# Attention stage of a small transformer tower: stacking, row sums and part of the row maxima issued at other places

**Profile.** How to read it: one execution, slowest core, us unless ns; L and a number is a source line. 1 busy time by engine, 2 the same in 40 slices (tenths; PEclk the granted TensorE clock), 3 DMA queues, 4 the chain that set the end, 5 groups by cost and what they waited for, 6 DMA issues and landing times. The chain is left out here.

```text
span 1845.1 us, 28981 instructions
## 1 busy us (share of the span) xinstructions
PE 1695.0 (92%) x10362; PEld 1097.4 (59%) x10362; DVE 1035.2 (56%) x2275; ACT 854.3 (46%) x1883; POOL 426.5 (23%) x437
## 2 busy tenths in 40 slices
PE   4789899999999999999999779888699999999998
PEld 2234344453544444535444268887599999999994
DVE  4676577766777777677778236765422332223215
ACT  1165466565665665666656522333233433333331
POOL 3265321212222212122221122211202220222020
PEclk9699899999999998999999988998699999999998
DMA  2555555545444555454454300000312210222004
GB/s 56 69 80 78 70 48 53 52 45 45 43 43 49 48 53 50 47 45 43 42 50 37 14 14 1 1 1 1 106 32 65 64 46 18 64 64 57 8 1 137
DMA packets 78192, 84.92 MB, mean 46 GB/s; under 512 B 26258, under 2 KB 51220, under 8 KB 78068
## 3 DMA queue, kind: packets, MB, share of 16 engines
q1 hardware_dynamic: 74996, 77.01, 32.5%
q0 software_dynamic: 3072, 6.30, 1.6%
HBM read 31.75 MB, written 6.29 MB: 21 GB/s over the span
## 5 line engine op out<-in xcount | busy, mean ns | idle before, releaser
L621 ACT ACTIVATE prob<-score_ps 128x512 f32<-128x512 f32 (+3 forms) x1152 | 509.1, 493 | 364.6 <-PE score_ps L786 360.4
L688 DVE TENSOR_REDUCE maxima<-max_ps 128x1 f32<-128x512 f32 (+3 forms) x912 | 552.7, 652 | 199.9 <-PE max_ps L769 173.2
L764 PE MATMUL max_ps<-ks,qs 96*128 96x512 bf16 (+3 forms) x1152 | 364.4, 341 | 36.2 <-DVE maxima L688 23.6
L786 PE MATMUL score_ps<-qs,ks 98*128 98x512 bf16 (+3 forms) x1152 | 365.4, 337 | 6.3 <-DMA qs<-shift_row 3.2
L573 POOL TENSOR_SCALAR_AFFINE_SELECT prob<-prob 128x512 f32<-128x512 f32 x192 | 126.5, 659 | 668.4 <-ACT prob L621 668.3
L1639 PE MATMUL z_ps<-pj,act_h 128*128 128x192 f32 x1536 | 278.2, 326 | 0.0
L1406 ACT ACTIVATE act_h<-fc_ps,fcb 128x512 f32<-128x512 f32 x192 | 131.9, 687 | 312.7 <-PE fc_ps L1626 312.6
L786 PEld LDWEIGHTS score_ps<-qs,ks 98*128 98x128 bf16 x1152 | 103.6, 99 | 271.3 <-ACT prob L621 170.9
L1639 PEld LDWEIGHTS z_ps<-pj,act_h 128*128 128x128 f32 x1536 | 256.3, 189 | 12.7
L804 PE MATMUL o_ps<-prob,v 128*17 128x512 f32 (+3 forms) x2304 | 247.4, 502 | 8.6 <-POOL prob L573 8.0
L1626 PE MATMUL fc_ps<-x1T,fc_high 128*128 128x512 f32 x576 | 223.1, 442 | 5.2 <-DVE fc_low L1485 5.2
(11 more groups left out here) (179 smaller groups left out, 1823.6 us busy)
## 6 DMA issues: line engine op xcount, KB each, us to landing
qs<-part SPq DMA_DIRECT2D x144, 128.0 KB, 5.2
ks<-part SPq DMA_DIRECT2D x144, 128.0 KB, 5.7
pj<-in_pj_w SPq DMA_DIRECT2D x16, 576.0 KB, 5.6
rsum_b<-rsum_row SPq DMA_DIRECT2D x192, 32.0 KB
fc_raw<-in_fc_w SPq DMA_DIRECT2D x16, 384.0 KB, 3.6
fc_raw<-in_fc_w SPq DMA_DIRECT2D x32, 192.0 KB, 3.7
out_rows<-nrm SPq DMA_DIRECT2D x16, 384.0 KB, 3.1
qs<-shift_row SPq DMA_DIRECT2D x96, 4.0 KB
```

The costliest lines, as they stand in the source:

```text
L621: act.activation(prob[:, w["before"].get("BLOCK", 0) % PROBS, w["h"], c:HALF], score_ps[:, w["before"].get("SCORE", 0) % SCORE_BANKS, c:HALF],
L688: dve.tensor_reduce(maxima[:, w["t"], w["h"]:w["h"] + heads, w["c"]:w["c"] + 1].rearrange("p h c -> p (h c)"), max_ps[:, n % MAX_BANKS, 0: ...
L764: ins = pe.matmul(max_ps[:, n % MAX_BANKS, keys * i:keys * (i + 1)], qs[0:STACK, w["g"], w["h"] + i, P * w["t"]:P * (w["t"] + 1)], ks[0:ST ...
L786: pe.matmul(score_ps[:, w["before"].get("SCORE", 0) % SCORE_BANKS, c:HALF], ks[:, w["g"], w["h"], P * w["kt"]:P * (w["kt"] + 1)], qs[:, w[ ...
```

**Starting point.**

| what | value |
|---|---|
| time, median of 3 (lowest to highest) | 1840.36 us (1840.01 to 1843.66) |
| the profiled execution: its time / its span | 1846.88 us / 1845.1 us |
| mean granted TensorE clock over the span | 0.946 |
| PE busy in the span | 1695.0 us (92%) |
| MAX products waiting for VectorE's maxima, 100 to 1040 us | 22.2 us, 27 times, longest 4.2 |
| value products waiting for GpSimd's mask, 100 to 1040 us | 6.9 us, 11 times, longest 1.5 |
| granted clock in the seven 20 us stretches from 200, 330, 450, 570, 690, 820 and 940 us | 0.66, 0.83, 0.83, 0.83, 0.74, 0.83, 0.83 |

**Task.**

```python
h = take(weight, tokens)                        # B=8 sequences, N=1024 tokens, D=192
h = h + attn(layernorm(h))                      # 12 heads of 16, causal softmax
h = h + ffn(layernorm(h))                       # channel attention, global norms, top-2 of 8 experts

def attn(x):
    q, k, v = heads(x @ Wq.T), heads(x @ Wk.T), heads(x @ Wv.T)
    scores = where(causal, q @ k.T * 16 ** -0.5, -inf)
    return merge(softmax(scores) @ v) @ Wo.T

def channel_attn(x):                            # heads over channels: 16 x 16 scores
    q, k, v = split(x @ W1 + b1)
    return (softmax(q.T @ k / sqrt(N)) @ v.T).T @ W2 + b2
```

**Change tried.** The six STACK pairs of a unit, issued before in slots 13 to 15 of first halves (three) and 1 to 9 of second halves (three), all stand in second halves, in slots 8 to 18. Of the next unit's maxima only the first 8 jobs stand in first halves; the last three of the first half's and its NEGATE move to the second half, whose list is then 32 jobs long, one for each score product. NORM, RECIP, BACK and the second-half SPREAD stand earlier; SUMS of first halves stands one slot later. The transfers of SHIFT become a job of their own, SHIFT_ROW. SUMS and BACK use 8 partitions for each head with 64 values each, and no longer 32 with 16 each; SPREAD stays at four transfers. In the channel stage the four weights get a semaphore each, and the first to be issued is the one that the first product needs.

```diff
+EARLY = 8
+def maxima_by_half(o, maxi):
+    if maxi is None:
+        return [], []
+    jobs = [*max_jobs(o, maxi, 0, 1), *max_jobs(o, maxi, 1, 1)]
+    return jobs[:EARLY], jobs[EARLY:]
...
 def step(o, g, maxi, prep, next_ln, outs, turns):
+    maxima_of = maxima_by_half(o, maxi)
...
         if half == 0:
             if prep is not None:
                 side += [(0, "QK", dict(g=prep, half=0)), (4, "PART", dict(g=prep, half=0)),
-                         (8, "QK", dict(g=prep, half=1)), (12, "PART", dict(g=prep, half=1)),
-                         *((13 + s, "STACK", dict(g=prep, s=s)) for s in range(3))]
+                         (8, "QK", dict(g=prep, half=1)), (12, "PART", dict(g=prep, half=1))]
             if g > 0 or outs:
-                side += [(6, "SUMS", dict(g=(g - 1) % G, half=1)), (15, "RECIP", {}), (15, "BACK", {}),
-                         (9, "NORM", dict(g=(g - 1) % G, half=0))]
-            side.append((5, "SHIFT", dict(g=g, half=1)))
+                side += [(7, "SUMS", dict(g=(g - 1) % G, half=1)), (15, "RECIP", {}), (15, "BACK", {}),
+                         (5, "NORM", dict(g=(g - 1) % G, half=0))]
+            side += [(5, "SHIFT", dict(g=g, half=1)), (7, "SHIFT_ROW", dict(g=g, half=1))]
...
         else:
-            side += [(6, "SUMS", dict(g=g, half=0)), (25, "RECIP", {}), (25, "BACK", {}), (30, "SPREAD", {})]
+            side += [(6, "SUMS", dict(g=g, half=0)), (20, "RECIP", {}), (20, "BACK", {}), (27, "SPREAD", {})]
             if g > 0 or outs:
-                side += [(3, "SPREAD", {}), (22, "NORM", dict(g=(g - 1) % G, half=1))]
+                side += [(3, "SPREAD", {}), (14, "NORM", dict(g=(g - 1) % G, half=1))]
             if maxi is not None:
-                side.append((2, "SHIFT", dict(g=maxi, half=0)))
+                side += [(9, "SHIFT", dict(g=maxi, half=0)), (9, "SHIFT_ROW", dict(g=maxi, half=0))]
             if prep is not None:
                 side.append((28 if g == 1 else 4, "VALUES", dict(g=prep)))
-                side += [(1 + 4 * (s - 3), "STACK", dict(g=prep, s=s)) for s in range(3, SLOTS)]
+                side += [(8 + 2 * s, "STACK", dict(g=prep, s=s)) for s in range(SLOTS)]
...
-        maxima = list(max_jobs(o, maxi, half, 1)) if maxi is not None else []
+        maxima = maxima_of[half]
...
-            sums = sb("sums", [P, HALF // 32], f32)
-            rsum = sb("rsum", [P, HALF // 32], f32)
+            sums = sb("sums", [8 * GROUP, HALF // 8], f32)
+            rsum = sb("rsum", [8 * GROUP, HALF // 8], f32)
...
-                        if kind == "SHIFT":
-                            sp.wait_ge(prep_drained, before("prep", w, 1, 2))
+                        if kind == "SHIFT_ROW":
+                            sp.wait_ge(prep_drained, before("prep", w, 1, 1))
...
-            weights_in = sem("weights2_in")
+            wk_in, wq_in, wvT_in, w2_in = (sem(f"{name}_in") for name in ("wk2", "wq2", "wvT2", "w2"))
...
-                for dst, src in ((wq_sb, wq2), (wk_sb, wk2), (wvT_sb, wvT2), (w2_sb, w2)):
-                    sp.dma_start(dst[:, :, :], src).then_inc(weights_in, 16)
+                sp.dma_start(wk_sb[:, :, :], wk2).then_inc(wk_in, 16)
+                sp.dma_start(wq_sb[:, :, :], wq2).then_inc(wq_in, 16)
+                sp.dma_start(w2_sb[:, :, :], w2).then_inc(w2_in, 16)
+                sp.dma_start(wvT_sb[:, :, :], wvT2).then_inc(wvT_in, 16)
...
                         if kind == "MIX":
-                            pe.wait_ge(weights_in, 16 * 4)
+                            pe.wait_ge(wk_in, 16)
...
                         if kind == "SCORES":
+                            pe.wait_ge(wq_in, 16)
```

More of the change, by code:

```diff
@@ L240, in head_order @@
     o.add("SHIFT", g=0, half=0)
+    o.add("SHIFT_ROW", g=0, half=0)
     return o
@@ L496, in work @@
                             wait(sp, rsum_done, before("RECIP", w))
-                            sp.dma_start(sums[:, :], on[DH:P:32, w["g"], half_of(w)].rearrange("p (j e) -> p j e", j=32)).then_inc(sums_in, 16)
+                            sp.dma_start(sums[:, :], on[DH:P:32, w["g"], half_of(w)].rearrange("p (j e) -> p j e", j=8)).then_inc(sums_in, 16)
                         if kind == "BACK":
@@ L501, in work @@
                             wait(sp, sums_spread, before("SPREAD", w, 16 * GROUP))
-                            sp.dma_start(rsum_row[:, :].rearrange("p (j e) -> p j e", j=32), rsum[:, :]).then_inc(rsum_back, 16)
+                            sp.dma_start(rsum_row[:, :].rearrange("p (j e) -> p j e", j=8), rsum[:, :]).then_inc(rsum_back, 16)
                         if kind == "SPREAD":
@@ L1128, in work @@
                         if kind == "UNITE":
+                            pe.wait_ge(wvT_in, 16)
                             pe.wait_ge(chain_out, before("UNITE", w, 4, 4))
@@ L1156, in work @@
                                 pe.wait_ge(rows_out_dve, before("ROWS", w, 1, 2))
+                            pe.wait_ge(w2_in, 16)
                             pe.wait_ge(out_out, before("OUT", w, 1, 1))
```

**After the run.** The edit saved 1.5% of the run time.

The changed kernel takes 1809.03 us, median of 4 runs (1807.24 to 1810.73), beside 1840.18 us for the kernel before. The medians lie 31 us apart. The ratio, which compares runs taken in turns and so is not quite the quotient of the medians, is 0.985, with a 95% interval of 0.9815 to 0.9886: about 1.5% faster. The profiled executions lie 39.6 us apart in span (1845.1 and 1805.5 us), more than the medians, because the profiled one of the kernel before took 1846.88 us, 6.7 us over its median.

A forecast was written before the change was run, and what follows sets the result against it. TensorE was taken to bound the attention stage; -12 idle, -18 clock, -5.5 channel stage, -1 tail and +6 new waits sum to -30.5 us, so about 1810 us, range 1794 to 1842.

The forecast's parts named there:

- The mechanism: Ends of batches 1 to 7: late sums hold VectorE at NORM, TensorE idles 21.8 us, then half clock costs 29 us.
- the clock's share of the gain: Ends of batches 1 to 7: 18 of the 29 us lost to the lowered TensorE clock come back.
- The queue: SyncE's queue at a batch end: BACK, issued at 560.11 behind six stacking transfers, let SPREAD go only at 566.50.
- 12 us of idle: Ends of batches 1 to 7: 12 of TensorE's 21.8 us of idle come back; the mask's 0.7 us waits stay.
- 6 us of new waits: Whole kernel: 6 us set against the gains for waits that the change itself brings.
- near its limit in a second half: Second halves: VectorE has 30 maxima of about 0.62 us while TensorE passes in some 20 us.
- The strongest way to the other side: Stacking lands 2 us late or NORM stalls VectorE, 20 units: 40 us, about 1860 us; chance of slower 0.15.
- The channel stage: Channel stage start: first product some 7 us earlier, next one waits for its own weights; 5.5 us gained.
- The tail: Tail: smaller descriptors' count of SUMS and BACK gives perhaps 1 us.

**Why the prediction was right, and where its terms were off.**

**The forecast held, in part by luck.** 1810 us had been forecast, in a range of 1794 to 1842, and 1809.03 us were measured beside 1840.18. The mechanism was right, but the exact number is luck: by the two traces, which lie 39.6 us apart, the clock's share of the gain was put some 10 us too low, and the medians, 31 us apart, lie nearer to the forecast because the profiled execution of the kernel before took 6.7 us more than its median.

**The main cause.** In the kernel before, six stacking transfers stood in SyncE's queue ahead of the transfer that brings the inverted row sums back (BACK). The sums came late to VectorE's NORM, VectorE stood, TensorE stood for VectorE's maxima at the end of each batch, and TensorE's clock then fell to half, for some 7 us at five of the seven ends and for 10 and 14 us at the other two. The number that shows it: with the stacking transfers moved, and nothing else, the ratio is 0.992 (0.9891 to 0.995), about half of the full change's gain (0.985), and TensorE's waits for the maxima fall from 22.2 to 6.2 us. In the traces that part alone makes batches 2 to 7 shorter by some 22 us, the full change by 26.8. With everything changed but the stacking transfers, the ratio is 1.0298. The earlier places of NORM, RECIP and BACK, the separate job for the shifted rows and the new layout of the row sums were not tried alone, so the rest of the gain is not divided among them.

**The queue.** The prediction read from BACK's 6.4 us between its issue and SPREAD's that it was waiting behind the stacking. That was right: 2.03 us with nothing ahead in the kernel after. The Trainium skill says on its page "DMA: Bandwidth & Descriptors", in "Queues, rings and completion order", that each DMA engine takes the descriptors of one issuing engine in ring order. The traces agree: from BACK's issue to SPREAD's it is 2.03 us with no stacking ahead, 6.39 us behind six stacking transfers and 7.10 us behind twelve.

**The share of idle time and clock.** Of the ends of seven batches, 12 us of idle and 18 us of clock were forecast, less 6 us of new waits, 24 us in all. The six batches from 2 to 7 alone gave 26.8 us, 8.2 of them idle time net of new waits and 18.6 clock. Up to the start of batch 2, TensorE's busy time fell by another 9.8 us and its idle time rose by 2.0. So the idle time, 6 us net, came out as forecast, and the clock's 18 us was the term too small: 18.6 us in the six batches alone and 28.4 us over both stretches. The new waits exist, the largest of them 6.2 us for the layer norm. The prediction also took VectorE to be near its limit in a second half, which TensorE was said to pass in some 20 us. In the kernel after it takes 24 to 28 us there from the first score product to the next unit's first, so VectorE had more room.

**That the clock follows the waits.** This was assumed from the order of events and then tested. Memsets on VectorE that bring TensorE's waits for the maxima from 2.0 to 13.3 us raised the time from 0.985 to 0.9934 of the kernel before, and the clock fell behind two of the ends of batches 2 to 7. Longer ones, 23.3 us of waits, brought the clock down behind all six and the time to 1.003. In the second of these traces batches 2 to 7 have 18.4 us of waits for the maxima, where the changed kernel has none, and TensorE's busy time over them is 22.4 us longer: once the clock falls, its loss here is at least as large as the waits that brought it down. The Trainium skill's page "TensorE: Matmul & The Clock Gate" describes in "HAM oscillation — how this bites in real kernels" how TensorE's waits between bursts of products drop the clock and make the next burst start at the lower one. By the granted clocks this case agrees, at each of seven batch ends before and at none of the ends of batches 2 to 7 after. The waits of that page's kernel are of some 3 to 5 us each; here three pieces of 0.7 to 1.4 us close together brought the clock down at four ends of the kernel before, and for this kernel the measurement decides.

**The strongest way to the other side.** It was said that all twelve stacking transfers might land after the next unit's maxima want them, and that NORM might then stand in a first half; with 40 us for that, about 1860 us. (That sum does not come out: 40 us on the forecast is 1850, and with every gain lost it is 1880.) Both mechanisms are real. With the stacking moved alone, TensorE waited 8.7 us for the stacked parts. In the changed kernel NORM does wait in first halves, and VectorE stands at it 10.5 us in all at the ends of batches 2 to 7, no less than the 10.1 of before. It costs TensorE little there, and the new split, which leaves only 8 maxima jobs in a first half, is a reason. With the old split and all else changed the ratio was 0.9941 (0.9913 to 0.997), TensorE waited 11.5 us for the maxima and 3.6 for the stacked parts. The prediction had seen the split only as more load for VectorE in second halves; in fact the rest of the change, without the new split, gained no more than the moved stacking transfers alone (0.992). That its longer second half is what lets the stacked parts land in time fits the traces (8.7, 3.6 and no such wait in the changed kernel) but was not tried by itself.

**The channel stage.** 5.5 us were forecast for the weights' own semaphores. The wait of 6.93 us did vanish. The part alone gave 0.9969 (0.9942 to 0.9996), and the two traces differ by 3.4 us over the whole stage. The direction is sure and the size is not. The step itself went nearly as forecast: the second weights' product started 14.6 us behind the stage's first product and not 21.3, but later parts of the stage gave some of this back, and why is open. (The forecast's own two times, 1093.56 and 1087.6 us, make 6.0 us and not 5.5.)

**The tail.** 1 us was forecast for the other layout of SUMS and BACK. That step missed. At the very end of the attention stage SUMS's issue to RECIP takes 2.03 us before and 1.91 after, BACK's issue to SPREAD's 2.28 and 2.03, RECIP itself 0.25 and 0.54 (64 columns and no longer 16), so the chain from SUMS to NORM went from 11.12 to 10.98 us. The Trainium skill's page "SBUF — State Buffer", in "The DMA setup-cost knee", says that each transfer has a fixed cost of about 2 us whatever its size; the 8 KB transfers here, with 2.03 and 2.28 us, agree. The last batch and its tail together gained only 0.6 us. The clock gave something back, as output products of 3.71 and 4.21 us before take 2.22 after, but TensorE's longest wait for NORM there grew from 5.35 to 6.69 us.

**What to carry to other kernels.**

A small transfer on which an engine depends should be issued ahead of bulk ones on the same queue, and its consumer placed by when it lands; moving bulk transfers is only half of the work, as what they then delay must have few dependents near it. Where the engine that bounds the kernel waits for 1 or 2 us, look at its clock in the microseconds behind: removing the wait may be worth twice its length or more. Test such parts together and alone: here one part alone gave half, the others without it cost 3%.

**What the runs showed of the hardware.**

Equal waits do not always bring TensorE's clock down. With 1.10 + 0.51 + 0.70 us of waits near a batch end, in the changed kernel with the shorter memsets, it stayed at 2.4 GHz at four of the ends of batches 2 to 7 and fell to 1.2 GHz at two of the same execution. In the kernel before, the ends of batches 2, 3, 4 and 7 had three such waits each, 2.8 to 3.2 us together (1.35 + 0.81 + 0.70 at batch 4), and it fell each time, though no single one of these waits was longer than 1.4 us.

The layout of a small SBUF transfer hardly mattered: 8 KB as 128 rows of 64 bytes or as 32 rows of 256 bytes took 2.28 and 2.03 us from its issue to that of the transfer that waits for it.
